# Moving a router's small Vector operations to other steps of an attention loop, running twelve shared tiles ahead of the routed ones, and laying out tokens four to a partition

## The chip, the cores and the metric

One Trainium2 chip, of which the program uses one core. The metric is the device time of one execution in microseconds (us). The kernel before was timed in three executions: 1578.96, 1584.31 and 1584.84 us, median 1584.31. One more execution ran under the profiler; it took 1580.35 us, of which the span from the first to the last recorded instruction is 1578.5 us.

## The reference

One decoder layer: cross attention (16 heads of 64) and then a mixture of experts (8 experts of width 352, two per token, and one shared expert). There are 32 batch entries of 56 tokens of width 128 (1792 tokens) and 1500 context rows for each entry. Cut to what is computed:

```python
x = x + _L0_xattn_ref(_layernorm(x), ctx_1024, Wq, Wk, Wv, Wo, bo)
x = x + _L0_ffn_ref(_layernorm(x), gate_w, expert_gate, expert_up, expert_down, shared_gate, shared_up, shared_down)
# attention: softmax(q k^T / 8) v per head, then Wo and bo
# ffn: shared = silu(x gw^T) * (x uw^T) dw^T
#      probs = softmax(x gate_w^T); the two largest, their weights divided by their sum
#      out = shared + sum over the two chosen experts of weight * ffn_expert(x)
```

## The kernel before

The engines' programs are written out by hand and meet through semaphores. The kernel has two stages.

**Attention.** The 32 batch entries are taken in 16 pairs (`PAIRS`), each of 14 steps (`STEPS`): step n of pair k works on one tile of 128 rows (head and token) of one entry. On TensorE (PE) a step computes three score blocks of 128 x 500 in tile S (L627 to L629, each product in three parts, hi by hi, hi by lo and lo by hi), some of the products of probabilities and context (Ups, L648 to L650), and the twelve transposes of the probabilities of the tile before (turned, L665). VectorE (DVE) takes the row maxima (L1101), subtracts for the low part of the transposed probabilities of the tile two back (pT_lo, L1078), and sums; ScalarE (ACT) does the exponentials (L929) and the high part (pT_hi, L943); GpSimd (POOL) divides the probabilities by their sum in three instructions of 500 columns (L553) and splits context and queries into high and low parts: ahead of these three instructions, in step 0 ctxT_hi, in step 1 ctxT_lo (L407), in step 2 A_hi and A_lo (L407), in step 3 ctx_hi, in step 4 ctx_lo, in step 5 `residual`, in step 6 nothing, and again from step 7. Pairs 0, 1 and 15 are written out, pairs 2 to 14 are a loop. In steps 3 to 6 PE also makes the next pair's queries (`project`), in step 7 the output of the pair before (`output`).

**The router inside attention.** While pair k runs, the tokens of pair k-1 are normalised (`normalise_row`, steps 8 to 13; the inverse square root by three Newton steps on POOL in step 10, `deviation`), transposed on PE (`turn_x2`, step 11), and multiplied by the gate (`logits`, step 12). Those of pair k-2 are routed on DVE: `beside(k, n, place)` puts one small instruction behind the first, second and third maximum or behind the splits (places 0 to 3) of each step. An excerpt of `route`, with the two places that later lines of this text speak of:

```python
                if (n, place) == (1, 2):
                    linked(q, 7)
                    nc.vector.scalar_tensor_tensor(out=best[:], in0=prob[:], scalar=tops[:, 0:1], in1=prefer[:],
                                                   op0=ALU.is_equal, op1=ALU.mult).then_inc(chain, 1)
...
                if (n, place) == (2, 2):
                    linked(q, 10)
                    nc.vector.scalar_tensor_tensor(out=rest[:], in0=sel12[:, 0, :], scalar=-2.0, in1=prob[:],
                                                   op0=ALU.mult, op1=ALU.add).then_inc(chain, 1)
```

These are L1186 and L1196; L1203 (step 3) is like the first. PE then counts the ranks (`ranks` and `totals`, in the middle of the scores of step 6), and POOL scatters the normalised rows with weight and token number to the experts' rows in DRAM by two indirect transfers (`scatter`, L487, step 8).

**Feed-forward.** `for i in range(NI + 2)` on every engine, NI = 49 tiles of 128 rows: 14 shared tiles and 35 routed ones, whose expert is read from a table. `AHEAD` shared tiles come first, then the routed ones, then the other shared ones. A tile is gate and up (PE, L794 to L796), silu (ACT), product (DVE, hid), transposes (PE, L804), high and low part (ACT, DVE) and down (PE, L823, L824). While the shared tiles ahead run, the last pair is normalised and routed (`last_pair`), the tables are worked out (`last_tables`, on one partition), and POOL and ACT split the weights of the eight experts (`gu_rest`, `d_rest`). A routed result is scattered by an indirect transfer on POOL (L605). When all have landed, SyncE (SP) loads the two results of each token (y_back, L387, tokens 128 apart side by side in a partition, so runs of 512 bytes in DRAM), DVE adds them (L1333, L1335), and SP stores.

## Time and profile before

| | us |
|---|---|
| median of three executions | 1584.31 |
| the profiled execution | 1580.35 |
| its span | 1578.5 |
| busy in the span: PE, DVE, POOL, ACT | 1505.5, 1194.5, 998.9, 955.3 |
| mean granted clock of TensorE | 0.977 of full speed |

A busy PE is not a PE at its peak: the ends of its instructions are modelled, and it may run at half its clock (1.2 in place of 2.4 GHz). The attention stage takes about the first 1440 us, the feed-forward stage the rest.

### The profile page before, as it was taken

To read this page: it belongs to the slowest core of one execution; us is meant where nothing else is said; L and a number is where in the kernel's file an instruction comes from. 1 tells how busy PE (TensorE), PEld (TensorE's weight loads), DVE (VectorE), ACT (ScalarE), POOL (GpSimd) and SP (SyncE) were. 2 spreads that over 40 slices of the span, in tenths; PEclk is the share of its full clock that TensorE was granted. 3 is DMA by queue.
4 is the path that set the end of the run, shared out by engine and by line. 5 is a ranking of instruction groups with operands and counts; after the bars stand their busy time and mean duration, and the time that the engine had idled before them with its cause. 6 is when DMAs were issued, how large, how long until landed. Compare 5 with 4: busy or idle time off the path is not lost.

```text
span 1578.5 us, 31318 instructions
## 1 busy us (share of the span) xinstructions
PE 1505.5 (95%) x8962; PEld 1352.4 (86%) x8962; DVE 1194.5 (76%) x2800; ACT 955.3 (61%) x2397; POOL 998.9 (63%) x1140
## 2 busy tenths in 40 slices
PE   8999999999999999999999999999999999997897
PEld 6889888888989888888989888888989898887797
DVE  6786877878786877878787877878787877874777
ACT  3766666655665656655665656566656666655474
POOL 4676667676666757676666757676665657667342
PEclk9999999999999999999999999999999999998899
DMA  8555111101110111101110111100110101112123
GB/s 160 81 102 85 55 40 46 39 25 39 45 39 22 42 39 45 39 25 39 45 39 22 42 39 45 39 28 37 45 39 28 39 37 45 40 64 98 28 66 101
DMA packets 67377, 77.78 MB, mean 49 GB/s; under 512 B 19392, under 2 KB 57008, under 8 KB 67328
## 3 DMA queue, kind: packets, MB, share of 16 engines
q1 hardware_dynamic: 65184, 73.01, 16.9%
q0 software_dynamic: 2144, 4.16, 0.8%
q8 instruction: 25, 0.41, 0.1%
q14 instruction: 24, 0.20, 0.1%
HBM read 63.24 MB, written 13.91 MB: 49 GB/s over the span
## 4 chain that ended last, share of the span: by engine, by line
PE 74%; DVE 9%; POOL 8%; issue 6%; ACT 1%; DMA 1%; POOLq 0%; DVEq 0%; SPq 0%; ACTq 0%
PE turned L665 14%; PE S L627 8%; PE Ups L648 8%; PE S L629 8%; PE S L628 7%; PE Ups L650 7%; PE Ups L649 7%; PE misc L680 3%; PE misc L692 3%; POOL ctx_lo L407 3%; POOL probs L553 3%; DVE r_best L1186 3%; DVE pT_lo L1078 2%; DVE small L1101 2%; PE Ups L823 2%
## 5 line engine op out<-in xcount | busy, mean ns | idle before, releaser
L929 ACT ACTIVATE probs<-S,small 128x500 f32<-128x500 f32 x672 | 450.1, 674 | 469.0 <-DVE small L1105 469.0
L553 POOL TENSOR_SCALAR probs<-probs,small 128x500 f32<-128x500 f32 x672 | 447.8, 683 | 447.8 <-DVE small L1090 434.6
L1078 DVE TENSOR_TENSOR pT_lo<-turned,pT_hi 125x512 fp32r<-125x512 f32 x672 | 452.0, 684 | 180.3 <-ACT pT_hi L943 179.1
L1101 DVE TENSOR_REDUCE small<-S 128x1 f32<-128x500 f32 x672 | 451.2, 677 | 121.0 <-PE S L629 118.1
L943 ACT ACTIVATE pT_hi<-turned 125x512 fp32r<-125x512 f32 x672 | 378.6, 601 | 67.6 <-PE turned L665 64.7
L665 PEld LDWEIGHTS turned<-ident,probs 128*125 128x125 f32 x2688 | 329.5, 187 | 51.4 <-issue 38.7
L665 PE MATMUL turned<-ident,probs 128*125 128x128 f32 x2688 | 339.0, 274 | 34.8 <-DVE pT_lo L1078 34.8
L648 PE MATMUL Ups<-pT_hi,ctx_hi 125*128 125x512 f32 (+1 forms) x768 | 285.8, 372 | 8.1 <-POOL ctx_lo L407 4.1
L627 PE MATMUL S<-ctxT_hi,A_hi 128*128 128x500 f32 x672 | 287.1, 427 | 1.7 <-POOL A_lo L407 1.7
L650 PE MATMUL Ups<-pT_hi,ctx_lo 125*128 125x512 f32 (+1 forms) x768 | 281.3, 366 | 0.0
L649 PE MATMUL Ups<-pT_lo,ctx_hi 125*128 125x512 f32 (+1 forms) x768 | 280.3, 365 | 0.0
L629 PE MATMUL S<-ctxT_hi,A_lo 128*128 128x500 f32 x672 | 268.5, 399 | 0.0
L628 PE MATMUL S<-ctxT_lo,A_hi 128*128 128x500 f32 x672 | 266.8, 397 | 0.0
L648 PEld LDWEIGHTS Ups<-pT_hi,ctx_hi 125*128 125x128 f32 x768 | 146.4, 191 | 34.2 <-issue 14.5
L649 PEld LDWEIGHTS Ups<-pT_lo,ctx_hi 125*128 125x128 f32 x768 | 147.0, 191 | 19.5
L650 PEld LDWEIGHTS Ups<-pT_hi,ctx_lo 125*128 125x128 f32 x768 | 145.5, 189 | 17.3
L629 PEld LDWEIGHTS S<-ctxT_hi,A_lo 128*128 128x128 f32 x672 | 130.3, 194 | 27.0
L627 PEld LDWEIGHTS S<-ctxT_hi,A_hi 128*128 128x128 f32 x672 | 130.3, 194 | 20.4 <-issue 1.9
L628 PEld LDWEIGHTS S<-ctxT_lo,A_hi 128*128 128x128 f32 x672 | 130.9, 195 | 17.8
L929 ACT ACTIVATION_READ_ACCUMULATOR probs<-S,small 128x1 f32 x672 | 133.3, 198 | 0.0
L407 POOL TENSOR_TENSOR ctx_lo<-raw,ctx_hi 125x1536 fp32r<-125x1536 f32 x32 | 111.5, 3486 | 0.0
L407 POOL TENSOR_TENSOR ctxT_lo<-raw,ctxT_hi 128x1500 fp32r<-128x1500 f32 x32 | 108.9, 3403 | 0.4
(192 smaller groups left out, 1564.4 us busy)
## 6 DMA issues: line engine op xcount, KB each, us to landing
raw<-ctxT SPq DMA_DIRECT2D x32, 750.0 KB
raw<-ctx SPq DMA_DIRECT2D x32, 750.0 KB
x_by_rank<-template SPq DMA_DIRECT2D x14, 516.0 KB, 9.5
gu_raw<-guT SPq DMA_DIRECT2D x9, 352.0 KB, 4.8
xs<-x_by_rank SPq DMA_DIRECT2D x35, 65.0 KB, 1.9
d_raw<-dT SPq DMA_DIRECT2D x9, 192.0 KB, 4.8
y_back<-y_by_choice SPq DMA_DIRECT2D x4, 256.0 KB, 3.9
x_res<-x_tok SPq DMA_DIRECT2D x16, 56.0 KB, 7.4
```

The costliest lines, as they stand in the source:

```text
L553: nc.gpsimd.tensor_scalar(pr[:, c], pr[:, c], rec_sum[:, n % 2:n % 2 + 1], 1.0, ALU.mult, ALU.mult).then_inc(norm_done, 1)
L627: nc.tensor.matmul(out, A_hi[u][:, r], ctxT_hi[u][:, c], start=True, stop=False)
L628: nc.tensor.matmul(out, A_hi[u][:, r], ctxT_lo[u][:, c], start=False, stop=False)
L629: nc.tensor.matmul(out, A_lo[u][:, r], ctxT_hi[u][:, c], start=False, stop=True).then_inc(s_ready, 1)
L648: nc.tensor.matmul(out, ctx_hi[u][:, c, :], pT_hi[half][:, c, :], start=(c == 0), stop=False)
L649: nc.tensor.matmul(out, ctx_hi[u][:, c, :], pT_lo[half][:, c, :], start=False, stop=False)
L650: mm = nc.tensor.matmul(out, ctx_lo[u][:, c, :], pT_hi[half][:, c, :], start=False, stop=(c == KC - 1))
L665: mm = nc.tensor.transpose(turned[q][0:KP, j, :], probs[(n - 1) % 2][:, c:c + KP], ident[:])
L929: nc.scalar.activation(probs[n % 2][:, t * THIRD:t * THIRD + THIRD], S[:, t, 0:THIRD], ACT.Exp, bias=neg_max[:, n % 2:n % 2 + 1], accum_ou ...
L943: nc.scalar.activation(pT_hi[half][:, q * CQ:q * CQ + CQ, place * P:place * P + P], turned[q][0:KP, :, :], ACT.Copy).then_inc(hi_done, 1)
L1078: nc.vector.tensor_tensor(pT_lo[half][:, c, r], turned[q][0:KP, :, :], pT_hi[half][:, c, r].bitcast(F32), ALU.subtract).then_inc(lo_done, 1)
L1101: nc.vector.tensor_reduce(part_max[:, t:t + 1], S[:, t, 0:THIRD], AX.X, ALU.max).then_inc(pmax_done, 1)
```

## The change

The router's instructions are separate functions now, and the places change. On DVE: the negated maximum of the logits (`shift`) and the reciprocal of the sum go to steps 1 and 2, the selection to steps 4 to 7 (`first_tied` at step 5 place 0, `others` at 5, 3, `second_tied` at 6, 1, `both_chosen` at 6, 3), the slots to steps 10 and 11. `prob` is computed on ACT (step 4). The sum of the two selections becomes part of `both_chosen`; the addition of rank and running count goes to PE, which accumulates `ident` by `carry` into the ranks (one more product, step 9). The normalised row is written at step 13 place 1 (before step 11), its transpose is in step 13, the logits in step 0 of the next pair. On POOL the third Newton step goes to step 12, `second_row` and `keep` to steps 0 and 1 of the next pair, `scatter` from step 8 to step 12.

At the end of attention: the low part of the normalised tokens lies in the memory of the probabilities, so POOL makes it after the last transposes; pair 14 is routed on DVE behind `copy_U`; x2 is rounded in four parts in step 12 of the last pair.

In the feed-forward stage: twelve shared tiles ahead; the last pair's Newton steps on DVE (`refine`); its router spread over the tiles 0 to 9, the tables over 35 partitions in tiles 10 and 11; `gu_rest` in two halves; another order of loads and weight splits. Tokens lie four to a partition (`by_group`), so the last loads and stores have runs of 2048 bytes (1024 for the last two tiles).

The core of the diff:

```diff
-AHEAD = 9
+AHEAD = 12
...
-CHAIN = 19
+NORM = 4
+CHAIN = 13
...
-GROUPS = (range(0, 4), range(4, 8), range(8, 11), range(11, 14))
+X2AT, LGAT, RKAT, TOAT = 128, 256, HPE * PT, HPE * PT + 8
+GROUPS = ((0, 4), (4, 4), (8, 4), (12, 2))
+SPANS = ((0, 0, P), (1, 0, P), (2, 0, P), (3, 0, 16), (3, 16, 72), (3, 72, P))
...
+        def by_group(rows, t0, n):
+
+            return rows[t0 * P:(t0 + n) * P, :].rearrange("(p j) d -> p j d", j=n)
...
+            for t0, n in GROUPS[:-1]:
+                sp.dma_start(acc_tok[:, t0:t0 + n, :], by_group(x1_dram, t0, n)).then_inc(acc_loaded, 16)
...
+            for g, (t0, n) in enumerate(GROUPS):
+                for c in range(2):
+                    sp.dma_start(y_back[:, c, t0:t0 + n, :], by_group(y_dram[c * TOK:(c + 1) * TOK, :], t0, n)).then_inc(y_loaded[g], 16)
...
-                if n == 8 and after_two(k):
+                if n == 12 and after_two(k):
                     scatter(k - 2)
                 if n == 5 and not first(k):
                     residual(k - 1)
-                if n == 12 and not first(k):
-                    second_row(k - 1)
-                if n == 13 and not first(k):
-                    keep(k - 1)
+                if n == 0 and after_two(k):
+                    second_row(k - 2)
+                if n == 1 and after_two(k):
+                    keep(k - 2)
                 if no_next(k) and n == STEPS - 2:
                     pool.wait_ge(A_made, AEV * PAIRS)
                     pool.wait_ge(x2T_kept, PAIRS - 2)
-                    x2_round(0, slice(0, (PAIRS - 2) * PT))
-                if no_next(k) and n == STEPS - 1:
-                    x2_rest(0, slice(0, (PAIRS - 2) * PT))
+                    for c in range(4):
+                        x2_round(c)
...
-                    deviation(k - 1)
+                    newton(k - 1, 0)
+                    newton(k - 1, 1)
+                if n == 12 and not first(k):
+                    newton(k - 1, 2)
                 g = k * STEPS + n
...
+            pool.wait_ge(t_ready, 3 * TILES * B)
+            for c in range(4):
+                x2_rest(c)
+            keep(PAIRS - 2)
+            pool.wait_ge(x2T_kept, PAIRS - 1)
+            x2_round(4)
+            x2_rest(4)
...
-            gu_rest(8)
+            d_rest(8)
             scatter(PAIRS - 1)
...
-                    if n == 6 and t == 0 and after_two(k):
-                        ranks(k - 2, S[0:PT, 0, RANKS:RANKS + E])
-                    if n == 6 and t == 1 and after_two(k):
-                        totals(k - 2, S[0:PT, 1, RANKS:RANKS + E])
...
+            def ranks(q):
 
                 pe.wait_ge(sel_ready, q + 1)
...
-            def totals(q, bank):
-                nc.tensor.matmul(bank, ones_r[:], sel[:], start=True, stop=True).then_inc(rank_made, 1)
+                if isinstance(q, int) and q == 0:
...
+                    pe.wait_ge(tri_rounded, 2)
...
-                if n == 11 and not first(k):
+                if n == 13 and not first(k):
                     turn_x2(k - 1)
-                if n == 12 and not first(k):
-                    logits(k - 1)
-                if beyond(k) and n == 2:
-                    ranks(PAIRS - 2, misc[0:PT, RKAT:RKAT + E])
-                    totals(PAIRS - 2, misc[0:PT, TOAT:TOAT + E])
+                if n == 0 and after_two(k):
+                    logits(k - 2)
+                if n == 9 and after_two(k):
+                    ranks(k - 2)
...
-                if n == 12 and not first(k):
-                    x2_columns(k - 1)
                 if n == 0 and after_two(k):
+                    x2_columns(k - 2)
+                if n == 2 and after_two(k):
                     exponential2(k - 2)
+                if n == 4 and after_two(k):
+                    probabilities(k - 2)
...
+            def probabilities(q):
+                act.wait_ge(route_chain, CHAIN * q + 1)
+                nc.scalar.activation(prob[:], r_exp[:], ACT.Copy, scale=r_rec[:, 0:1]).then_inc(prob_ready, 1)
...
+                if beyond(k) and n == 1:
+                    shift(PAIRS - 2)
+                    sum_inverse(PAIRS - 2)
+                if beyond(k) and n == 2:
+                    highest(PAIRS - 2)
...
+                    slot_rows(PAIRS - 2)
...
+                    if (n, place) == (13, 1):
+                        dve.wait_ge(r_rstd_ready, NEWTON * (k - 1) + NEWTON)
+                        row_normalised(k - 1)
+                if after_two(k):
+                    if (n, place) == (1, 2):
+                        shift(k - 2)
+                    if (n, place) == (2, 2):
+                        sum_inverse(k - 2)
+                    if (n, place) == (4, 2):
+                        highest(k - 2)
+                    if (n, place) == (5, 0):
+                        first_tied(k - 2)
+                    if (n, place) == (5, 1):
+                        first_place(k - 2)
+                    if (n, place) == (5, 2):
+                        first_chosen(k - 2)
+                    if (n, place) == (5, 3):
+                        others(k - 2)
+                    if (n, place) == (6, 0):
+                        second(k - 2)
+                    if (n, place) == (6, 1):
+                        second_tied(k - 2)
+                    if (n, place) == (6, 2):
+                        second_place(k - 2)
+                    if (n, place) == (6, 3):
+                        both_chosen(k - 2)
+                    if (n, place) == (7, 1):
+                        weight_sum(k - 2)
+                    if (n, place) == (7, 2):
+                        weight_inverse(k - 2)
+                    if (n, place) == (7, 3):
+                        weights(k - 2)
+                    if (n, place) == (10, 0):
+                        pick_ranks(k - 2)
+                    if (n, place) == (10, 1):
+                        count_up(k - 2)
+                    if (n, place) == (10, 2):
+                        slots(k - 2)
+                    if (n, place) == (11, 1):
+                        slot_rows(k - 2)
...
+            def both_chosen(q):
+                linked(q, 9)
+                need(dve, rank_made, q)
+                nc.vector.scalar_tensor_tensor(out=sel[:], in0=best[:], scalar=place_of[:, 0:1], in1=sel12[:, 0, :],
+                                               op0=ALU.is_equal, op1=ALU.add).then_inc(sel_ready, 1)
+                nc.vector.tensor_scalar(sel12[:, 1, :], best[:], place_of[:, 0:1], None, ALU.is_equal).then_inc(route_chain, 1)
+
...
+            def pick_ranks(q):
+                dve.wait_ge(rank_made, q + 1)
+                linked(q, 12)
+                nc.vector.tensor_tensor(pick[:], rank_bank.unsqueeze(1).broadcast_to([PT, 2, E]), sel12[:], ALU.mult
+                                        ).then_inc(picked, 1)
+
+            def count_up(q):
+                nc.vector.tensor_tensor(carry[:], total_bank, carry[:], ALU.add).then_inc(counted, 1)
...
+            def refine(n):
+
...
+                    dve.wait_ge(r_rstd_ready, NEWTON * q + n)
+                nc.vector.tensor_scalar(r_term[:], r_rstd[:], r_rstd[:, 0:1], r_half[:, 0:1], ALU.mult, ALU.mult).then_inc(r_term_made, 1)
+                dve.wait_ge(r_term_made, NEWTON * q + n + 1)
...
```

## Rows read from the trace of the kernel before

**Rows 1.** The page, the chain that ended last by line:
```profile
PE turned L665 14%; PE S L627 8%; PE Ups L648 8%; PE S L629 8%; PE S L628 7%; PE Ups L650 7%; PE Ups L649 7%; PE misc L680 3%; PE misc L692 3%; POOL ctx_lo L407 3%; POOL probs L553 3%; DVE r_best L1186 3%; DVE pT_lo L1078 2%; DVE small L1101 2%; PE Ups L823 2%
```

**Rows 2.** Timeline of PE, first score product of some steps (start, us, ...):
```profile
103.74 0.47 PE L627 MATMUL S<-ctxT_hi,A_hi 128*128 128x500 f32 x1
...
187.60 0.47 PE L627 MATMUL S<-ctxT_hi,A_hi 128*128 128x500 f32 x1
...
642.97 0.48 PE L627 MATMUL S<-ctxT_hi,A_hi 128*128 128x500 f32 x1
...
731.57 0.47 PE L627 MATMUL S<-ctxT_hi,A_hi 128*128 128x500 f32 x1
...
1336.86 0.47 PE L627 MATMUL S<-ctxT_hi,A_hi 128*128 128x500 f32 x1
```

**Rows 3.** One pair's step 1: timelines of POOL, DVE, PE (idle before in brackets):
```profile
638.38 3.39 POOL L407 TENSOR_TENSOR ctxT_lo<-raw,ctxT_hi 128x1500 fp32r<-128x1500 f32 x1
...
638.89 2.91 DVE L1186 SCALAR_TENSOR_TENSOR r_best<-r_prob,tops,prefer 112x8 f32<-112x8 f32 x1
...
642.54 0.67 PE L665 MATMUL turned<-ident,probs 128*125 128x128 f32 x4 [2.15 <-DVE pT_lo L1078]
```

**Rows 4.** The step after: windows (us, busy of five engines, clock, DMA):
```profile
642.97:650.50 7.53, 7.27 (x37) 6.43 (x35) 6.24 (x14) 3.13 (x8) 5.02 (x5) 0.77 0.25 98
```

**Rows 5.** Line L1186 (min/median/max ns, first and last start):
```profile
L1186 DVE SCALAR_TENSOR_TENSOR r_best<-r_prob,tops,prefer x16: 370/2885/2931, 196.8 to 1460.5; 112x8 f32<-112x8 f32 x16
```

**Rows 6.** Timelines of POOL and DVE: the division beside L1203; L1196 alone:
```profile
651.25 2.00 POOL L553 TENSOR_SCALAR probs<-probs,small 128x500 f32<-128x500 f32 x3 [1.96 <-DVE small L1090]
...
652.72 0.54 DVE L1203 SCALAR_TENSOR_TENSOR r_best<-r_rest,tops,prefer 112x8 f32<-112x8 f32 x1
...
1463.76 0.17 DVE L1196 SCALAR_TENSOR_TENSOR r_rest<-sel,r_prob 112x8 f32<-112x8 f32 x1
```

**Rows 7.** Waits of PE from 300 to 1300 us (total us, times, longest):
```profile
PE turned L665 <- DVE pT_lo L1078: 26.2, 21, 2.1
PE Ups L648 <- POOL ctx_lo L407: 3.2, 11, 0.4
```

**Rows 8.** The scatter: POOL's second transfer in step 8; median us to landing:
```profile
686.14 0.94 POOL L487 DMA_INDIRECT x_by_rank<-xw,slot_at  x1 [0.30 <-issue]
...
x_by_rank<-xw,slot_at POOLq DMA_INDIRECT x32, 2.4
```

**Rows 9.** Timelines of PE and ACT from the end of attention to the routed tiles:
```profile
1431.94 0.61 PE L648 MATMUL Ups<-pT_hi,ctx_hi 125*128 125x384 f32 x1 [3.72 <-issue]
...
1440.04 0.32 PE L794 MATMUL S<-g_hi,x_hi 128*128 128x352 f32 x1
...
1449.94 0.45 PE L698 MATMUL misc<-ident,xw 112*128 112x112 f32 x1 [3.88 <-DVE xw L1167]
...
1453.36 1.28 ACT L963 ACT_TABLE_LOAD   x1
...
1475.87 0.55 PE L804 MATMUL turned<-ident,hid 128*128 128x128 f32 x3 [3.35 <-DVE hid L1290]
...
1482.87 0.66 PE L794 MATMUL S<-gu_hi,xh 128*128 x1 [0.63 <-DVE xl L1278]
```

**Rows 10.** Timelines of DVE and SP: first and last routed result; last loads and add:
```profile
1490.43 0.35 DVE L1311 SCALAR_TENSOR_TENSOR y_sb<-Ups,xs,y_part 128x128 f32<-128x128 f32 x1
...
1561.16 0.35 DVE L1311 SCALAR_TENSOR_TENSOR y_sb<-Ups,xs,y_part 128x128 f32<-128x128 f32 x1
...
1564.17 5.14 SPq L387 DMA_DIRECT2D y_back<-y_by_choice  x8
...
1575.48 0.56 DVE L1335 TENSOR_TENSOR acc_tok<-acc_tok,y_back 128x384 f32<-128x384 f32 x1
```

**Rows 11.** Windows as in rows 4 (last two numbers: DMA share, GB/s):
```profile
1418.00:1419.00 1.00, 1.00 (x6) 0.85 (x5) 1.00 (x3) 0.04 (x1) 1.00 (x3) 1.00 1.06 392
...
1566.00:1567.00 1.00, 1.00 (x10) 0.82 (x8) 0.75 (x2) 0.49 (x1) 0.00 (x0) 1.00 1.01 300
```

More of the change, by code:

```diff
@@ L81, in build_kernel @@
         ident = sb(st, "ident", [P, P])
[L84 to L86 removed]
+        xnT = sb(st, "xnT", [P, TOK])
         x_res = sb(st, "x_res", [PT, D])
@@ L557, in _ @@
             residual(PAIRS - 1)
+            second_row(PAIRS - 2)
             pool.wait_ge(ctx_split, B)
@@ L979, in _ @@
             d_round(0)
-            for e in range(1, RAW):
+            exponential2(PAIRS - 2)
+            probabilities(PAIRS - 2)
+            for e in range(1, RAW + 1):
                 gu_round(e)
             copy_U(PAIRS, -2)
+            d_round(1)
+            d_round(2)
             def round_x(r):
@@ L1118, in step @@
                     beside(k, n, 3)
-                if beyond(k):
-                    for m in ((0, 1, 2), (3, 4, 5), (6, 7))[n]:
-                        for place in range(4):
-                            beside(k, m, place)
-            def beside(k, n, place):
-                if n >= 8 and not first(k):
-                    normalise_row(k - 1, n, place)
-                if n < 8 and after_two(k):
-                    route(k - 2, n, place)
-            def linked(q, c):
-                dve.wait_ge(chain, CHAIN * q + c)
```

523 lines of the change are left out of this document (283 added, 240 removed).

## Prediction, written before the changed kernel was run

> **What bounds the kernel now.** I read the chain that ended last first. Nearly all of it is PE work, but one line does not belong there: r_best, an instruction on 112 x 8 numbers, holds 3% of the span, some 47 us [rows 1]. So I asked that line alone: 16 times, median 2885 ns, least 370 [rows 5]. Then the timelines around one of them. POOL starts the low part of ctxT at 638.38 and ends at 641.77; r_best starts at 638.89 on DVE and ends at 641.80, 0.03 us behind it [rows 3]. It waits for POOL's instruction, not for data. Two more rows say which wait it is: L1203, the same operation, starts inside POOL's division (651.25 to 653.25 in three instructions) and ends at 653.26, while L1196, of the same kind, takes 0.17 us where POOL does nothing [rows 6]. So a DVE instruction that reads two SBUF tensors stands until POOL's running instruction ends; the wait is at most one POOL instruction.
>
> The bill falls on PE. Behind r_best stands the subtraction that frees a bank of transposes, and PE waits 2.15 us for it [rows 3]. In the 7.53 us after it TensorE's mean granted clock is 0.77 [rows 4]: for part of it PE ran at 1.2 in place of 2.4 GHz, having been idle before. The list of waits shows that this is the rule: 26.2 us in 21 waits, the longest 2.1, in a stretch of eleven pairs [rows 7]. Eleven of 2.15 are 23.6; the other ten are 0.26 each, behind r_rest.
>
> What a pair costs is seen at PE's steps. Pair 1, which routes nothing, runs from 103.74 to 187.60: 83.86 us. A routed pair runs from 642.97 to 731.57: 88.60 us. The thirteen pairs 2 to 14 run from 187.60 to 1336.86: 1149.26 us, 88.40 each [rows 2]. The router's own work is small; what a routed pair costs more, 4.74 us, is the wait and the slow clock.
>
> After attention the limits are others. PE stands 3.72 us before 1431.94 (DVE's `copy_U` is queued behind the routing of pair 14), 3.88 us for the last pair's normalised rows (Newton on POOL) and 3.35 us for hid, which is queued behind the tables on DVE [rows 9]. Routed tiles start at 1482.87, 42.83 us after the first shared tile, though nine tiles at the routed pace of (1561.16 - 1490.43)/34 = 2.08 us are only 18.7 us [rows 9, 10].
>
> **The change, part by part.** *The moves on DVE.* first_tied (step 5, place 0) and second_tied (6, 1) now run beside POOL's division of the tile before, or behind it; others (5, 3) and both_chosen (6, 3) beside nothing but `residual`. Each waits between nothing and one third of 2.00 us, 0.67 [rows 6]. I take nothing for PE: r_rest's delays, about a microsecond, cost PE 0.26 us in a step without PE's extra `project` work [rows 7]; steps 3 to 6 have that work as cover. Were the cover gone, four waits of 0.67 would be 2.7 us a pair; that is the upper bound. The chain of 19 links becomes 13; instructions that leave DVE (prob, the two additions) were hidden, as is prob's place on ACT: nothing.
>
> *Added on PE.* Ranks, carry and totals are three products of 8 columns in step 9, where two stood in step 6. Pair 1 has none. Between nothing and three quarters of four transposes (0.67 us), 0.5 [rows 3]; I take 0.25, the middle.
>
> *Moves on POOL.* Two Newton steps instead of three stand ahead of step 10's division, and thereby ahead of ctx_lo, for which PE waits 3.2/11 = 0.29 us a pair [rows 7]. That goes. At step 12 POOL now has scatter and the third Newton step; behind them stands the division of tile 12, whose transposes PE asks for only in step 13, and behind `row_normalised` (13, 1), which waits for the third Newton step and for the landing of the scatter, stand one maximum and two subtractions. The second transfer lands 2.4 us after its issue [rows 8]. From the order of POOL's work I estimate its issue about 2.5 us ahead of (13, 1), so the wait is nothing to a few tenths; if it is late, see the third rival. `second_row` and `keep` move to steps 0 and 1: two short copies ahead of divisions that have no POOL chain before them; nothing. SP's queue is as before in the loop.
>
> So a pair becomes 83.86 + 0.25 - 0.29 = 83.82 us. Thirteen are 1089.7 in place of 1149.3: 59.6 us. Pair 15 routes too and is taken to lose the same (one r_best a pair, median 2885 ns [rows 5]): 88.60 - 83.82 = 4.8. Sum for attention: **64.4 us**, bounds 64.4 - 14 x 2.7 = 27 and 68.
>
> *The end of attention.* `copy_U` goes ahead of all but two short instructions. The wait of 3.72 us [rows 9] shrinks by between nothing and all of it; I take 2.0, since the last subtraction and the exponential that `sum_inverse` waits for stay in front. In pair 15 scatter, four roundings and Newton stand ahead of a division that the drain of the pipeline needs: 0.5 lost. Sum **1.5**, bounds -1 and 3.7.
>
> *Up to the routed tiles.* Twelve tiles instead of nine, without the two named waits. If only these two go: 42.83 - 3.88 - 3.35 + 3 x 2.08 = 41.8. If PE were fed throughout: 12 x 2.08 = 25 and some 6 for the output product and the two row transposes (an estimate: a third of the 16.9 us that now stand beside tiles and waits), 31. Two table loads of 1.28 us stay on ACT [rows 9], and DVE's chain has some 40 links of 0.17 us or a little more [rows 6], two to five beside each tile, of which I take half, 3.4 us, as not hidden: 31 + 2.6 + 3.4 = 37. Saved: **5.8**, bounds 1 and 11.8. The weight splits on POOL must end before the scatter of the last pair; the Newton steps leave POOL and the low parts of x2 come in, and if POOL is late for it the upper bound, 41.8, holds.
>
> *The end.* Now the last routed result ends at 1561.51, 17.0 us before the end, with three tiles' PE work in between that is ahead now. After: 2.66 us to the first load as now (1564.17 - 1561.51), 1.8 until the transfers run at full share (window at 1566), 1.835 MB at 392 GB/s, 4.7, the last group's two additions 0.7 (two tiles, each under 0.56), and 2.46 from the last addition's end (1576.04) to the span's end: 12.3 [rows 10, 11]. Saved: **4.7**. The rate is that of the weight loads, with runs of 1536 and 2816 bytes; with runs of 512 bytes the same sixteen engines, equally full, move 300 [rows 11], and with that the end is 13.7. Bounds 2 and 6.
>
> On this last point the Trainium skill speaks against the gain: DMA: Bandwidth & Descriptors, under Specifications, gives 512 bytes as the least transfer for line rate, so by it runs of 2048 bytes would be no faster than those of 512. The windows differ from it, 300 against 392 GB/s at a full share; by the page the sum would be about 1505.5, by the rows 1504.
>
> Sum: 64.4 + 1.5 + 5.8 + 4.7 = 76.4. The profiled execution took 1580.35: **1504 us**. The runs shown have their median 4.0 higher; a measured time may lie as much above this.
>
> **The rivals.** *New places, old wait.* The divisions or scatter hold DVE again, so that half the loop's gain is lost: 14 x 2.4 = 33 us, about 1537. For it: every division is a POOL instruction that reads SBUF, and L1203 shows that it holds DVE [rows 6]. Against: the hold is at most 0.67, and PE's waits of 0.26 behind r_rest show what a longer one costs. Chance 0.13.
>
> *It doesn't do what it says.* The 4.74 us are DVE's load, not the port; without the wait DVE would be as late. For it: a routed pair has some 30 small DVE instructions more. Against: r_rest and L1203 delay DVE too and PE hardly waits. Then only the feed-forward gains are left: 1568 to 1580. Chance 0.04.
>
> *Slower.* `row_normalised` stands on DVE at (13, 1) until the scatter's rows have landed, each pair, with maxima and subtractions behind it, and PE then waits and slows as it does now. The landing has 2.4 us as median [rows 8]. PE notices about a microsecond after my estimated 2.5; to eat 76 us and make the kernel 8 us slower takes 84/14 = 6 us a pair, so a landing of 9.5 us or more. Then about 1588. Nothing in the rows shows that. Chance 0.03.
>
> **How the numbers follow.** The forecast has 0.80, with a range of its own from 1491 (all of ctx_lo, a fed PE: 68 + 3.7 + 11.8 + 6) to 1517 (60 + 0 + 1 + 2, the first with 0.3 us a pair for the new places). To hold eight in ten the range need take in only a part of the first rival: 1490 to 1528. A measurement of this kernel tells 0.5%, 8 us, from no change. Faster by more: 0.80 + 0.13 + part of the second rival, 0.94; within: 0.03; slower: 0.03.
>
> **What would show it.** r_best's line at 0.2 to 0.7 us, no wait of PE for pT_lo in the loop, a clock of 1.00 there, pairs of 83 to 85 us, no wait for ctx_lo; routed tiles some 37 us after the first shared tile; 12 to 13 us from the last routed result to the end. Wrong would be: PE waits in steps 5, 6 or 13, or pairs over 86 us.

## The result, and the profile after

The changed kernel takes 1530.32 us (median of 4, 1528.50 to 1532.50), the kernel before 1583.99 us (median of 4): a ratio of 0.967 [0.964, 0.969]. It is faster by 54 us, where 76 were predicted, and 2 us above the predicted range of 1490 to 1528. The profiled execution took 1528.50 us.

Most of the loop's part came, 48.3 of 59.6 us. First the page: the header and the shares of the chain that ended last, by line. DVE's r_best, 3% in [rows 1], is gone; a landing of the scatter (`x_by_rank<-xw,slot_at`) is new in it.

```profile
span 1526.8 us, 31353 instructions
PE turned L682 19%; PE Ups L665 10%; PE S L644 10%; PE Ups L667 10%; PE Ups L666 10%; PE S L646 9%; PE S L645 9%; PE misc L697 3%; PE misc L709 3%; PE Ups L841 1%; PE turned L822 1%; DMA x_by_rank<-xw,slot_at 1%; PE S L812 1%; PE S L814 1%; PE S L813 1%
```

The view of r_best's line, with its least, median and longest duration in ns, answers to [rows 5]:

```profile
L1282 DVE SCALAR_TENSOR_TENSOR r_best<-r_prob,tops,prefer x16: 217/219/228, 216.5 to 1415.1; 112x8 f32<-112x8 f32 x16
```

From 2885 ns to 219. The windows of one routed pair and of the end of pair 15 (busy time and count of each engine, then the granted clock, the DMA share and GB/s):

```profile
526.66:611.12 84.46, 84.40 (x510) 75.97 (x510) 64.28 (x157) 54.27 (x139) 58.22 (x66) 1.00 0.11 39
1360.00:1380.00 20.00, 16.55 (x78) 13.58 (x77) 10.26 (x23) 10.32 (x28) 13.03 (x25) 0.83 0.51 183
```

In the pair the clock stays at 1.00, where [rows 4] had 0.77 behind a wait, and PE is busy 84.40 of 84.46 us. PE's timeline at the first score of step 0 in pairs 1, 2, 6, 7 and 15, beside [rows 2]:

```profile
102.33 0.47 PE L644 MATMUL S<-ctxT_hi,A_hi 128*128 128x500 f32 x1
...
185.75 0.48 PE L644 MATMUL S<-ctxT_hi,A_hi 128*128 128x500 f32 x1
...
526.66 0.49 PE L644 MATMUL S<-ctxT_hi,A_hi 128*128 128x500 f32 x1
...
611.12 0.49 PE L644 MATMUL S<-ctxT_hi,A_hi 128*128 128x500 f32 x1
...
1286.71 0.47 PE L644 MATMUL S<-ctxT_hi,A_hi 128*128 128x500 f32 x1
```

The thirteen pairs 2 to 14 take 1100.96 us in place of 1149.26: 48.3 gained of 59.6. A pair takes 84.45 where 83.82 was predicted, and pair 2 takes 87.51. The timelines of POOL, DVE and PE show why pair 2 is longer: POOL stands 3.68 us ahead of the first scatter, DVE's `row_normalised` (L1261) waits for that scatter to land, and PE waits behind.

```profile
265.99 1.19 POOL L495 DMA_INDIRECT x_by_rank<-xw,slot_at  x1 [3.68 <-issue]
...
269.81 0.61 DVE L1261 TENSOR_SCALAR xw<-x_row,r_mv,r_rstd 112x128 f32<-112x128 f32 x1 [3.07 <-DMA x_by_rank<-xw,slot_at]
...
270.40 0.37 PE L682 MATMUL turned<-ident,probs 128*125 128x128 f32 x1 [1.62 <-POOL probs L574]
```

Behind the loop the change lost time where the prediction had a gain. From the last step of pair 15 (1361.76) to the end pass 165.0 us, in the kernel before 162.0 (1416.55 to 1578.5); predicted were 12 us less than before. Two places show in the timelines. The first is around that last step:

```profile
1359.92 1.02 POOL L495 DMA_INDIRECT x_by_rank<-xw,slot_at  x1 [0.16 <-issue]
1361.25 0.94 POOL L495 DMA_INDIRECT x_by_rank<-xw,slot_at  x1 [0.30 <-issue]
1362.21 3.43 POOL L520 TENSOR_SCALAR x_hi<-xnT 128x512 fp32r<-128x512 f32 x4
...
1367.53 0.63 DVE L1261 TENSOR_SCALAR xw<-x_row,r_mv,r_rstd 112x128 f32<-112x128 f32 x1 [3.46 <-DMA x_by_rank<-xw,slot_at]
...
1367.48 0.38 PE L682 MATMUL turned<-ident,probs 128*125 128x128 f32 x1 [1.37 <-POOL probs L574]
...
1369.67 0.55 PE L682 MATMUL turned<-ident,probs 128*125 128x128 f32 x1 [1.49 <-DVE pT_lo L1107]
```

The second transfer lands 6.2 us after its issue, not 2.4 [rows 8]; four roundings of x2 (L520) stand on POOL ahead of the division that PE asks for; PE waits twice, and the clock of the window above is 0.83. The second place lies in the feed-forward front:

```profile
1394.31 0.94 POOL L495 DMA_INDIRECT x_by_rank<-xw,slot_at  x1 [0.30 <-issue]
1395.28 1.81 POOL L502 TENSOR_TENSOR gu_lo<-gu_raw,gu_hi 128x352 fp32r<-128x352 f32 x2
1397.05 0.98 POOL L508 TENSOR_TENSOR d_both<-d_raw,d_both 128x384 fp32r<-128x384 f32 x1
1398.00 1.80 POOL L502 TENSOR_TENSOR gu_lo<-gu_raw,gu_hi 128x352 fp32r<-128x352 f32 x2
1399.77 0.98 POOL L508 TENSOR_TENSOR d_both<-d_raw,d_both 128x384 fp32r<-128x384 f32 x1
1400.72 1.80 POOL L502 TENSOR_TENSOR gu_lo<-gu_raw,gu_hi 128x352 fp32r<-128x352 f32 x2
1402.77 0.29 POOL L482 COPY xw<-xw 112x128 f32<-112x128 f32 x1 [0.26 <-DVE xw L1261]
...
1396.71 5.89 DVE L1261 TENSOR_SCALAR xw<-x_row,r_mv,r_rstd 112x128 f32<-112x128 f32 x1 [0.71 <-DMA x_by_rank<-xw,slot_at]
...
1402.66 0.45 PE L715 MATMUL misc<-ident,xw 112*128 112x112 f32 x1 [6.92 <-DVE xw L1261]
```

`row_normalised` of the last pair has its data at 1396.71 and takes 5.89 us. It passes six ends of POOL instructions (a line with x2 holds two) and finishes when POOL has come to `second_row` (L482), which waits for it. PE stands 6.92 us. Routed tiles start 45.9 us after the first shared one (1386.98 to 1432.88); 37 were predicted, 42.83 it was. The window of this stretch, called the front from here on, has PE busy for 31.88 us; the other 14.0 it waits:

```profile
1386.98:1432.88 45.90, 31.88 (x217) 29.32 (x217) 30.59 (x92) 20.03 (x43) 27.81 (x36) 0.93 0.14 44
```

At the end, on DVE's and SP's timelines, 14.8 us pass from the last routed result (1512.03) in place of 17.0 [rows 10]; 12.3 were predicted:

```profile
1511.68 0.35 DVE L1471 SCALAR_TENSOR_TENSOR y_sb<-Ups,xs,y_part 128x128 f32<-128x128 f32 x1
...
1518.11 0.69 DVE L1481 TENSOR_TENSOR acc_tok<-acc_tok,y_back 128x512 f32<-128x512 f32 x1 [2.72 <-DMA y_back<-y_by_choice]
...
1521.09 0.69 DVE L1481 TENSOR_TENSOR acc_tok<-acc_tok,y_back 128x512 f32<-128x512 f32 x1 [1.55 <-DMA y_back<-y_by_choice]
...
1524.21 0.42 DVE L1483 TENSOR_TENSOR acc_tok<-acc_tok,y_back 128x256 f32<-128x256 f32 x1
...
1514.61 3.91 SPq L396 DMA_DIRECT2D y_back<-y_by_choice  x8
```

### The profile page after: what moved, and what is told of

Same layout as the page of the kernel before. It is cut to its first block, busy times and chain, and to the rows that moved or that the text cites. A ratio compares the mean times of both kernels' runs of the same rounds, so it can differ in the third digit from the quotient of the medians.

```text
span 1526.8 us, 31353 instructions
## 1 busy us (share of the span) xinstructions
PE 1482.2 (97%) x8994; PEld 1334.6 (87%) x8994; DVE 1142.6 (75%) x2774; ACT 956.5 (63%) x2413; POOL 1000.5 (66%) x1149
## 4 chain that ended last, share of the span: by engine, by line
PE 91%; DVE 3%; POOL 2%; DMA 2%; issue 1%; ACT 1%; SPq 0%; POOLq 0%; DVEq 0%; ACTq 0%
PE turned L682 19%; PE Ups L665 10%; PE S L644 10%; PE Ups L667 10%; PE Ups L666 10%; PE S L646 9%; PE S L645 9%; PE misc L697 3%; PE misc L709 3%; PE Ups L841 1%; PE turned L822 1%; DMA x_by_rank<-xw,slot_at 1%; PE S L812 1%; PE S L814 1%; PE S L813 1%
## 5 line engine op out<-in xcount | busy, mean ns | idle before, releaser
L682 PE MATMUL turned<-ident,probs 128*125 128x128 f32 x2688 | 334.1, 273 | 7.8 <-DVE pT_lo L1107 4.6
L644 PE MATMUL S<-ctxT_hi,A_hi 128*128 128x500 f32 x672 | 279.3, 416 | 2.0 <-POOL A_lo L414 1.7
L646 PE MATMUL S<-ctxT_hi,A_lo 128*128 128x500 f32 x672 | 260.6, 388 | 0.0
L645 PE MATMUL S<-ctxT_lo,A_hi 128*128 128x500 f32 x672 | 260.1, 387 | 0.0
L646 PEld LDWEIGHTS S<-ctxT_hi,A_lo 128*128 128x128 f32 x672 | 126.0, 187 | 25.5
L644 PEld LDWEIGHTS S<-ctxT_hi,A_hi 128*128 128x128 f32 x672 | 126.6, 188 | 22.2 <-issue 3.3
L645 PEld LDWEIGHTS S<-ctxT_lo,A_hi 128*128 128x128 f32 x672 | 126.9, 189 | 17.0
```

The costliest lines, as they stand in the source:

```text
L644: nc.tensor.matmul(out, A_hi[u][:, r], ctxT_hi[u][:, c], start=True, stop=False)
L645: nc.tensor.matmul(out, A_hi[u][:, r], ctxT_lo[u][:, c], start=False, stop=False)
L646: nc.tensor.matmul(out, A_lo[u][:, r], ctxT_hi[u][:, c], start=False, stop=True).then_inc(s_ready, 1)
L682: mm = nc.tensor.transpose(turned[q][0:KP, j, :], probs[(n - 1) % 2][:, c:c + KP], ident[:])
```

## The experiments

The theory after reading the trace: the wait for POOL's instruction was the loop's loss, as predicted; the tail lost because `row_normalised`, which the change moved behind a scatter, met (a) a scatter that lands late and a fuller POOL queue in pair 15, and (b) a POOL that never pauses in the front. The rivals: DVE's load for the first; data or landing for the second. A time without a ratio beside it is that of a single execution; those of the changed kernel differ by up to 4.0 us, so there the argument goes by the traces.

**The wait itself, put back.** One instruction is added in each routed pair, beside POOL's low part of ctxT in one kernel, beside an idle POOL (place (6, 3)) in the other.

```diff
+ if (n, place) == (1, 2):
+     nc.vector.scalar_tensor_tensor(out=probe[:], in0=prefer[:], scalar=2.0, in1=prefer[:], op0=ALU.mult, op1=ALU.mult)
```

> The changed kernel with one more DVE instruction in each of the 14 routed pairs: a product of two 112x8 SBUF tensors into a scratch tile that nothing reads, at the place where POOL has just begun the low part of ctxT (3.42 us). If the wait that the change removed is that of a DVE instruction with two SBUF operands for POOL's running instruction, it starts about 0.5 us into POOL's instruction, ends with it (about 2.9 us), PE waits about 2 us for the low part of the probabilities behind it and slows, and a pair goes from 84.45 to about 88.6 us as before: 14 x 4.2 = 59 us, about 1588. If it is DVE's load instead, the instruction costs its own 0.2 us: 14 x 0.2 = 3 us at most, 1528 to 1533.

> The same added instruction, in step 6 at the last place, where POOL is idle for some four microseconds. By the wait for POOL: 0.2 us for the instruction and no change of the time, 1528 to 1532. By DVE's load: the same cost as beside POOL's long instruction, whatever that is.

They took 1578.06 us and 1530.16. The line's view, beside and free, and PE's list of waits from 300 to 1300 us (total, times, longest) of the first:

```profile
L1192 DVE SCALAR_TENSOR_TENSOR probe<-prefer x14: 2815/2832/2860, 197.2 to 1342.8; 112x8 f32<-112x8 f32 x14
```

```profile
L1192 DVE SCALAR_TENSOR_TENSOR probe<-prefer x14: 153/155/158, 227.1 to 1325.8; 112x8 f32<-112x8 f32 x14
```

```profile
PE turned L683 <- DVE pT_lo L1108: 23.6, 11, 2.2
```

The same instruction costs 2832 ns in one place and 155 in the other. Beside POOL it brings back PE's eleven waits of 2.15 us [rows 7] and 47.7 us in all, 3.4 a pair; the 4.2 expected were too many. DVE's load is refuted as the cause, the wait is shown.

**The front: POOL idle for `row_normalised`.**

```diff
  scatter(PAIRS - 2)
+ second_row(PAIRS - 1)
  gu_rest(4)
  ...
- second_row(PAIRS - 1)
  d_rest(3)
```

> In the feed-forward front row_normalised of the last pair took 5.89 us on DVE and ended only when POOL fell idle at 1402.5 (six ends of POOL instructions passed before), and PE waited 6.92 us for its rows. Here POOL's second_row of the last pair, which waits for row_normalised, stands directly behind the scatter of pair 14, so that POOL is idle when row_normalised starts. If POOL's unbroken run of instructions held it: it takes 0.3 us, PE's wait falls from 6.92 to about 1.3 us, the routed tiles start some 40 us after the first shared tile in place of 45.9, and the time falls by 5 to 6 us, to about 1525. If it waits for its own data, or for the landing of the scatter: 5.9 us as before and no change, 1530.

1524.20 us, ratio 0.964 [0.961, 0.966]; 6.1 us less than the changed kernel. The timelines of DVE and POOL:

```profile
1397.42 0.35 DVE L1261 TENSOR_SCALAR xw<-x_row,r_mv,r_rstd 112x128 f32<-112x128 f32 x1 [0.73 <-DMA x_by_rank<-xw,slot_at]
...
1397.93 0.29 POOL L482 COPY xw<-xw 112x128 f32<-112x128 f32 x1 [1.97 <-DVE xw L1261]
```

0.35 us in place of 5.89, after the same landing: it was POOL, not the data. The front is 41.4 us.

**Pair 15: landing and roundings.** First the weights alone behind the scatter, then also the roundings one step later.

```diff
  sp.wait_ge(ctx_split, B)
+ sp.wait_ge(xs_sent, 32 * (PAIRS - 2))
  for e in range(RAW):
      load_weights(e)
```

```diff
- if no_next(k) and n == STEPS - 2:
+ if no_next(k) and n == STEPS - 1:
```

> In pair 15 the scatter is issued at 1359.9 and 1361.3 while 3.8 MB of expert weights are being loaded, and row_normalised waits for its landing until 1367.5. Here SP issues the weights only when that scatter has landed. If the weights in the DMA queues make the landing late: it lands about 2.4 us after its issue, at 1364. But the third Newton step, behind four roundings of x2 on POOL, ends at 1366.4 and holds row_normalised too, so that the gain is 1 us at most here: 1529 to 1530. If the landing alone is the wait, 3 us or more come back: 1526 to 1527. If the landing is late for another reason it stays at about 1367.5, and the time stays.

> Weights behind the scatter of pair 13, as in the run before it, and the four roundings of x2 on POOL moved from ahead of step 12's division to ahead of step 13's, in pair 15, where POOL stood idle 3.45 us. If landing and roundings together held row_normalised and the division of tile 12: row_normalised starts at its usual place, some 2 us before it does with the weights moved alone, PE's waits of 1.4 and 1.5 us go, and from step 13 of pair 15 to the first shared tile 21 to 22 us pass in place of 25.2 (22.8 with the weights alone): 1526 to 1528. If PE is as late without them, 22.8 or more and 1530.

1530.01 us, ratio 0.967 [0.965, 0.970], and 1527.41 us, 0.965 [0.963, 0.966]. DVE's timeline with the weights alone, then with both:

```profile
1370.22 0.34 DVE L1262 TENSOR_SCALAR xw<-x_row,r_mv,r_rstd 112x128 f32<-112x128 f32 x1 [2.44 <-POOL r_rstd L475]
```

```profile
1366.38 0.34 DVE L1262 TENSOR_SCALAR xw<-x_row,r_mv,r_rstd 112x128 f32<-112x128 f32 x1
```

With the weights out of the way the landing is no longer what it waits for (2.4 us again), but Newton's third step behind the roundings is; without both it does not wait. From step 13 to the first shared tile 25.2, 22.8 and 19.8 us pass in the three kernels. This stretch and the front vary against each other: the changed kernel and six others with its code there take 22.4 to 26.0 us for the stretch. So I add the front: up to the first routed tile pass 71.1 to 72.2 us in the changed kernel and four that differ from it there by a few small DVE instructions at most, 68.7 with the weights behind and 67.7 with both. The time falls by 0.3 and 2.9 us. Both together are a gain; what the weights are worth alone is not settled, as one trace shows 2.4 us and the time of four executions nothing clear. The roundings were not moved alone.

**Routing beside an idle POOL.** Between 1380.3 and 1388.4 DVE routes pair 14 while POOL makes the low parts of x2, and several of its instructions are held. On the kernel with `second_row` early, scatter and with it a wait is put ahead of three of the low parts.

```diff
- for c in range(4):
-     x2_rest(c)
+ x2_rest(0)
+ scatter(PAIRS - 2)
+ for c in range(1, 4):
+     x2_rest(c)
```

> The kernel with second_row early (1524.2) and, besides, the scatter of pair 14 moved on POOL ahead of the low parts of x2 of the second to fourth group, so that POOL waits, idle, while DVE routes pair 14. If the routing there (16 instructions in 7.3 us, three of them 1.3 to 1.5 us) is held by POOL's low parts: r_best, r_rest and sel take 0.2 to 0.3 us, the routing 4 us, the scatter goes out some 5 us earlier, row_normalised of the last pair no longer waits for its landing, and about 1 us is gained: 1522.5 to 1523.5. If DVE itself is that slow, 7.3 us as before and no gain; the idle POOL then costs up to 3 us: 1524 to 1527.

1531.45 us, 0.967 [0.965, 0.968]: 7 us slower than without it, worse than either theory gave. The timelines of POOL, DVE and PE:

```profile
1390.00 1.02 POOL L495 DMA_INDIRECT x_by_rank<-xw,slot_at  x1 [5.74 <-DVE slot_at L1345]
...
1384.51 0.23 DVE L1305 SCALAR_TENSOR_TENSOR r_best<-r_rest,tops,prefer 112x8 f32<-112x8 f32 x1
...
1396.88 0.45 PE L823 MATMUL turned<-ident,hid 128*128 128x128 f32 x1 [2.95 <-POOL hid L604]
```

r_best is free (0.23 us), so POOL had held it. But the slots wait for PE's ranks at 1388.4, which stand behind the last products of attention: the slow routing had been hidden. POOL stands 5.74 us for nothing, and PE then waits for a memset that POOL reaches late.

**Which instruction is held?** `row_normalised` of the front as a scalar_tensor_tensor; a 112x8 product ahead of it (the line of the first experiment, behind the same wait for the scatter's landing); the weights' low parts uncut.

```diff
- row_normalised(q)
+ need(dve, xs_sent, 32 * q)
+ nc.vector.scalar_tensor_tensor(out=xw[:, 0, 0:D], in0=x1_row[:], scalar=r_mv[:, 0:1],
+                                in1=r_rstd[:, 0:1].broadcast_to([PT, D]), op0=ALU.subtract,
+                                op1=ALU.mult).then_inc(x2_ready, 1)
```

```diff
- for f in (slice(0, HID), slice(HID, 2 * HID)):
-     ins = nc.gpsimd.tensor_tensor(lo[:, f], gu_raw[e % RAW][:, f], hi[:, f].bitcast(F32), ALU.subtract)
- ins.then_inc(gu_split, 1)
+ nc.gpsimd.tensor_tensor(lo, gu_raw[e % RAW][:], hi.bitcast(F32), ALU.subtract).then_inc(gu_split, 1)
```

> The changed kernel with row_normalised of the last pair, in the front, written as a scalar_tensor_tensor with two SBUF tensors (the second one a column read 128 times) in place of tensor_scalar with two columns; POOL's order is unchanged. The routing of pair 14 shows that a scalar_tensor_tensor gets its turn at the end of each POOL instruction. If the form decides: it ends with POOL's running instruction, in at most 1 us, and PE's wait of 6.9 us falls to about 2. If POOL's unbroken run holds every DVE instruction that needs it: 5.9 us as before, 1530.

> The changed kernel with one more DVE instruction ahead of row_normalised of the last pair, in the front: the product of two 112x8 SBUF tensors, nothing reads it. If POOL's unbroken run there lets no DVE instruction through that needs the port: this one takes some 5.5 to 6 us and row_normalised behind it 0.4. If a short one gets its turn at the end of a POOL instruction, as the 112x8 instructions of the routing did, and only a long one (112x128) does not: 0.2 to 1 us for this one, and row_normalised is held 5 us behind it. The time stays in both, 1528 to 1533.

> The changed kernel with the low parts of the gate and up weights in one POOL instruction of 704 columns each, as before the change, in place of two of 352 without a wait between them. If the cut in two (the second half follows without a wait) keeps DVE out: row_normalised of the last pair ends with the running POOL instruction, in at most 1.7 us, and PE's wait of 6.9 us becomes 1.5 to 3; about 1525. If any run of POOL instructions that are ready one behind the other holds it: 5 to 6 us as before, 1529 to 1532.

1533.57, 1530.74 and 1528.88 us. DVE's timelines, in that order:

```profile
1401.55 5.96 DVE L1415 SCALAR_TENSOR_TENSOR xw<-x_row,r_mv,r_rstd 112x128 f32<-112x128 f32 x1 [0.73 <-DMA x_by_rank<-xw,slot_at]
```

```profile
1396.10 5.83 DVE L1416 SCALAR_TENSOR_TENSOR probe<-prefer 112x8 f32<-112x8 f32 x1 [0.71 <-DMA x_by_rank<-xw,slot_at]
1401.86 0.33 DVE L1262 TENSOR_SCALAR xw<-x_row,r_mv,r_rstd 112x128 f32<-112x128 f32 x1
```

```profile
1397.09 5.49 DVE L1259 TENSOR_SCALAR xw<-x_row,r_mv,r_rstd 112x128 f32<-112x128 f32 x1 [0.21 <-DMA x_by_rank<-xw,slot_at]
```

Neither form (two were tried), nor size (two), nor the cut decides: whichever instruction comes first is held to the end of POOL's run.

**What lets it through?** First four of the 112x8 products, in tiles 0, 3, 4 and 5 (if i in (3, 4, 5), and i == 0); then POOL's order left as it is, with a pause after each of its weight splits from the fifth expert on.

```diff
  ins.then_inc(gu_split, 1)
+ if e >= 4:
+     pool.wait_ge(gu_split, e + 1)
```

> The changed kernel with four more DVE instructions in the front, each the product of two 112x8 SBUF tensors that nothing reads: in tile 0, while POOL runs the six halves of weights ahead of the scatter of pair 14 without a pause, and in tiles 3, 4 and 5, in POOL's next unbroken run, behind second_row. If any unbroken run of POOL's weight splits keeps DVE out to its end: the first is held for several microseconds, to the scatter at 1393, and one of the others past more than one POOL instruction. If it is the scatter's issue just ahead of the run that does it: the first one, and those of tiles 3 to 5, end with the POOL instruction that runs (at most 1 us each), and only row_normalised is held 5.9 us.

> The changed kernel in which POOL, from the weights of the fifth expert on, waits for the end of its own low part of the gate and up weights before it goes on: POOL's order and work are as after the change, only a gap of 0.1 to 0.3 us stands between those instructions and the next. If it is the gapless issue of POOL's instructions that keeps DVE out of its turn: row_normalised ends at the first such gap, 0.5 to 2 us after its start in place of 5.9, and PE's wait of 6.9 us falls to 2 or 3; about 1526. If a gap that short is not enough: 5.9 us and about 1530, and what gives DVE its turn stays open.

1531.05 and 1523.64 us. The view of the products' two lines, then the timelines with the pause:

```profile
L1404 DVE SCALAR_TENSOR_TENSOR probe<-prefer x1: 520/520/520, 1389.7 to 1389.7; 112x8 f32<-112x8 f32 x1
...
L1419 DVE SCALAR_TENSOR_TENSOR probe<-prefer x3: 156/626/1542, 1404.5 to 1413.3; 112x8 f32<-112x8 f32 x3
```

```profile
1394.25 1.82 POOL L502 TENSOR_TENSOR gu_lo<-gu_raw,gu_hi 128x352 fp32r<-128x352 f32 x2
1396.15 1.01 POOL L510 TENSOR_TENSOR d_both<-d_raw,d_both 128x384 fp32r<-128x384 f32 x1
...
1395.68 0.48 DVE L1263 TENSOR_SCALAR xw<-x_row,r_mv,r_rstd 112x128 f32<-112x128 f32 x1 [0.66 <-DMA x_by_rank<-xw,slot_at]
```

The products end at once, or with the first or the second POOL instruction that they meet; neither expectation holds, since the 1.54 us are held past one end with no scatter ahead. With the pause DVE is let in at the first gap, which is 0.08 us long (1394.25 + 1.82 to 1396.15), and PE's 6.92 us become 1.46. So POOL's issue without a gap can keep DVE out, and a gap of a tenth of a microsecond ended it, in one execution against eleven kernels without the gap that hold it for 5.5 to 6.0 us. Why a gapless end let DVE through in the routing, and not here, stays open. One difference is left: the instruction held past several ends was each time one that had waited for the landing of a scatter, issued by POOL just ahead of its run, and the products let in had not. The pause shows that scatter and landing alone do not hold it; no run shows whether they are needed beside the gapless run.

**The layout at the end, undone.**

```diff
- return rows[t0 * P:(t0 + n) * P, :].rearrange("(p j) d -> p j d", j=n)
+ return rows[t0 * P:(t0 + n) * P, :].rearrange("(j p) d -> p j d", j=n)
```

> The changed kernel with the old token layout at the end (128 consecutive tokens to a tile, runs of 512 bytes) and with x2 rounded without the stride that goes with it. By the rate of the windows, 300 GB/s with 512-byte runs against the 334 to 381 seen with 2048, the 14.8 us from the last routed result to the end become 15 to 16; the low parts of x2 take 1.2 us a group in place of 1.5, the roundings some 2 us less in all. Net 1529 to 1531.5. If the layout were worth 1.4 us or more by itself: 16.2 us for the end. If it is worth nothing: 14.8 or less, and 1528 to 1530.

1530.15 us, 0.966 [0.964, 0.968]: no difference. The end takes 15.7 us (1512.71 to 1528.4), so the layout is worth 0.9 there, or more, as the other kernels with it take 13.7 to 14.8. Its strides on POOL cost about as much: the four roundings in step 12 of pair 15 take 3.43 us with them and 1.97 without, the four low parts 4.83 and 4.00.

**Three tries on the loop and the front.** The third Newton step in step 11; an idle indirect transfer in pair 1; all 14 shared tiles ahead (the last two on the best kernel, below).

```diff
- if n == 12 and not first(k):
+ if n == 11 and not first(k):
      newton(k - 1, 2)
```

```diff
+ if isinstance(k, int) and k == 1 and n == 8:
+     pool.indirect_dma_start(out=y_dram, out_offset=bass.IndirectOffsetOnAxis(
+         ap=spare_ids[:, 0:1].bitcast(U32), axis=0), in_=ident[:], in_offset=None).then_inc(warmed, 16)
+ if isinstance(k, int) and k == 1 and n == 12:
+     pool.wait_ge(warmed, 16)
```

```diff
- AHEAD = 12
+ AHEAD = 14
```

> The changed kernel with the third Newton step on POOL in step 11, behind the low part of ctx, in place of step 12. The profile after has steps 12 and 13 of a routed pair 0.2 us longer each than those of pair 1, which has no scatter. If POOL's queue there (scatter and Newton step ahead of a division, 3.5 us) is the reason: the division of tile 12 is 1.1 us earlier, both steps lose 0.1 to 0.2 us, a pair goes from 84.45 to 84.1 or 84.2, and 4 to 5 us are gained. If the Newton step is as much in the way in step 11, whose division follows the low part of ctx without a gap: step 11 or 12 grows by as much, and a pair stays at 84.4 or takes more.

> The best kernel so far (1520.2) with an indirect transfer more on POOL in step 8 of pair 1, to rows that nothing reads. In every run POOL stands 3.5 to 3.7 us for nothing that the profile shows ahead of the first scatter, in pair 2, and that pair takes 3.05 us more. If the first indirect transfer pays for itself: POOL stands in pair 1, where it has time, not in pair 2, whose steps 12 and 13 become 5.75 us like the others, and 3 us are gained: 1517. If it is the place in POOL's program (its instructions arriving late): 3.6 us there as before, 1520.

> The best kernel so far (1520.2) with all 14 shared tiles ahead of the routed ones. In the profile with 12 the routed tiles start 41.2 us after the first shared tile, with PE waiting 3.7 us in their last steps and for the routed rows. If that start hangs on DVE's chain and the tables: the two tiles more fill these waits, the start moves by 1 to 2.5 us, the end loses two tiles' work but waits for the scattered rows as long; 1517.5 to 1520. If PE is the limit by then: the start moves by the 4.2 us that two tiles take, and the time stays or grows by up to 1.5.

With Newton earlier 1537.50 us, and a pair takes 85.04: PE waits for the low part of the probabilities 12 times again, 0.3 us each. Moving it cost 0.6 us a pair; what the 0.2 us of steps 12 and 13 are is taken up below. With the idle transfer 1520.52 us, 0.960 [0.959, 0.961], and POOL's timeline:

```profile
154.98 1.19 POOL L535 DMA_INDIRECT y_by_choice<-ident,spare_ids  x1 [0.17 <-issue]
...
267.74 1.03 POOL L497 DMA_INDIRECT x_by_rank<-xw,slot_at  x1 [3.28 <-issue]
```

The first transfer costs nothing of its own; POOL stands at the same place of its program as before. So it is not the first indirect transfer that pays. That POOL's instructions come late was not tested, but the traces fit it: in all seventeen kernels with the scatter in step 12 a packet of the instruction queue q14 starts while POOL stands, 1.96 to 2.04 us ahead of that scatter (in the profile after, at 263.95). With 14 tiles 1524.10 us, 0.962 [0.961, 0.963], 3.6 longer than the kernel with the idle transfer: the routed tiles start 43.2 us after the first shared one in place of 41.2, and the time from there to the end is hardly shorter (92.7 for 93.2): behind the routed tiles the two tiles' work had been hidden, ahead of them it is not.

**The best version**: the three edits of `second_row`, weights and roundings, as shown above, in one kernel.

> The changed kernel with second_row of the last pair early on POOL, the weights behind the scatter of pair 13 and the four roundings of x2 in step 13. If the two losses are separate their gains add: 1530.3 - 6.1 - 2.9 = 1521.3 us; both PE waits behind them are gone. If the one hides the other, no better than the first alone: 1524.

1520.23 us (median of 5), ratio 0.961 [0.960, 0.963]. The gains add. It beats both kernels, by 10 and 63 us.

## Why the prediction was right and where it failed

| Term | predicted | measured |
|---|---|---|
| thirteen routed pairs | 59.6 | 48.3 |
| pair 15, to its last step | 4.8 | 4.6 |
| ahead of pair 2 | 0 | 1.9 |
| last step of attention to first shared tile | 1.5 | -1.7 |
| first shared to first routed tile | 5.8 | -3.1 |
| routed tiles and end | 4.7 | 1.7 |
| sum | 76.4 | 51.7 |

*The mechanism of the loop* was right: a 112x8 instruction with two SBUF operands stood until POOL's instruction ended, PE waited, and its clock fell. The row of r_best, the clock of 1.00 and the added instruction show it. PE's wait for ctx_lo went too. The new places cost nothing that PE notices, as taken.

*The size of a pair* is the term that missed most, 11.3 us. A pair is 0.63 us longer than the sum had it, 8.2 in thirteen, and pair 2 takes 3.05 more. Pair 1 takes 83.42 after the change, a routed pair 1.03 more. Step 9 has 0.41 of it, where 0.25 was taken: the prediction counted three products and the trace has four, as the one with `carry` runs as two. Step 0 has 0.2 for the logits, which stood in pair 1 of the kernel before, and so in the 83.86, and are not in pair 1 now. Steps 12 and 13 have about 0.2 each, where nothing was taken. It is not the scatter: step 12 takes 5.56 us in pair 1, which has none, and in pair 15, which has it, and 5.73 to 5.75 in each of the thirteen pairs of the loop. PE's timelines of step 12 in pair 6, of the loop, and in pair 15, which is written out:

```profile
599.61 0.48 PE L644 MATMUL S<-ctxT_hi,A_hi 128*128 128x500 f32 x1
...
601.95 0.49 PE L665 MATMUL Ups<-pT_hi,ctx_hi 125*128 125x512 f32 x1
```

```profile
1356.20 0.48 PE L644 MATMUL S<-ctxT_hi,A_hi 128*128 128x500 f32 x1
...
1358.38 0.47 PE L665 MATMUL Ups<-pT_hi,ctx_hi 125*128 125x512 f32 x1
```

The first product of Ups starts 2.34 us into the step in the loop and 2.18 outside it. In the loop the trace has instructions on registers on PE's sequencer just ahead of it, as a wait's value depends on the pair there; in pairs 1 and 15 it has none. Step 13 likewise takes 5.58 in pair 14, the last of the loop, and 5.76 to 5.78 in pairs 3 to 13. So about 0.2 us goes with the loop in each of the two steps; that those register instructions are the cause no run tests.

*The third rival* named the right instruction and the wrong place. `row_normalised` does wait for the scatter's landing, but in two of the pairs; elsewhere the estimated gap is enough. The price at 14 pairs was worked out, at one it was not. In pair 15 the weights, 544 KB an expert from seven experts, were in the queues: I read the order of SP's queue in the loop, and not past its end.

*The end of attention.* `copy_U` came better than taken: PE's wait of 3.72 us [rows 9] is 0.90. The half microsecond set down for scatter, roundings and Newton in pair 15 was 3 to 6: 22.4 to 26.0 us in the stretch, against 19.8 with both causes out. That is 3.7 less than before, the upper bound of the prediction.

*The front* is where the mechanism failed, and it missed by 8.9 us. Newton's steps left POOL for DVE, and with them went POOL's pauses: in the kernel before POOL stood idle when the last pair was normalised. The prediction priced a wait for POOL at one POOL instruction at most. Here it was a run of them, and PE's 3.88 us [rows 9] became 6.92. On this the Trainium skill, SBUF — State Buffer, under Who interferes with whom, says of DVE in its 2-port modes: "Whoever issues first gets the shared pair for the whole instruction". The added instruction, which ends with POOL's (2832 ns), behaves so, and the 5.89 us past six ends differ: there the turn went, it seems, from one POOL instruction to the next.

The estimate of the fed engine held: PE is busy 31.9 us in the front, near the 31 taken. It waits 14.0, where 6 were taken. With POOL idle for `row_normalised` it still waits 9.4 in the best version, so some 3 us of the miss are other waits. From step 13 of pair 15 to the first routed tile the kernel before took 66.3 us; 59.0 were predicted, 71.1 came, and the best version takes 60.9.

*The end.* The first load comes 2.58 us after the last result, as predicted. But the second group lands 6.5 us later, and then six additions of three groups stand one behind the other, 3.5 us, where the sum had only the last two, 0.7. The 392 GB/s were too high as well: the six windows from 1516 to 1522 have 277 to 381, 332 in the mean, little above the 300 of 512-byte runs [rows 11]. So the Trainium skill's line rate from 512 bytes (DMA: Bandwidth & Descriptors, Specifications) came nearer than the rate that I took from the weight loads.

## What to carry to other kernels

A stall behind another engine's instruction need not end with that instruction where the engine has the next one ready; look for where its queue pauses, and before a step is moved off that engine, ask what its pauses let through. A new wait that is free in the loop has to be read again in the first pass, the last pass and the code behind the loop, where the queues hold other things. Where two causes stand at one place, taking out one may show little in the time, as with the weights here; the run without both shows what the place costs.

## What the runs showed of the hardware that was not expected

Behind a scatter's landing one DVE instruction was held past up to six ends of POOL instructions (5.5 to 6.0 us in eleven kernels), in two forms and two sizes, and a gap of 0.08 us let it in. A scatter that lands in 2.4 us took 5.5 to 6.7 with weight loads in the queues. POOL stands 2.4 to 3.7 us ahead of the first scatter, in its first pass through the loop, in every kernel here that has the scatter in step 12, and a packet of the instruction queue starts 2.0 us before it ends. About 0.2 us of PE's steps 12 and 13 went with the loop and was not there in the pairs written out.
